# One VectorE step moved ahead of another at the end of each turn of an attention kernel

## The diff under test

Two steps of VectorE at a turn's end are exchanged. `finish_c11` of the next pair's quarter 0 comes first, `low_parts` of tile `j + 2`, quarter 0, second. In the last turn there is no next pair, and the list stays the same there; 13 of the 14 turns are touched. No instruction is added or taken away, and the other engines' lists stay as they are.

```diff
                 finish_c12(i, v, 3)
                 finish_c22(i, v, 3)
-                low_parts(i, j + 2, 0)
                 if more:
                     finish_c11(i, v + 1, 0)
+                low_parts(i, j + 2, 0)
                 finish_c21(i, v, 3)
                 low_parts(i, j + 2, 1)
```

## The program it belongs to

```python
def _L0_gnn_ref(H, A, W_Q, W_K, W_V):      # H 4096x256, A 4096x4096, W 256x256
    scale = 1.0 / jnp.sqrt(jnp.asarray(H.shape[1], dtype=H.dtype))
    HQ = H @ W_Q
    HK = H @ W_K
    scores = jnp.einsum('nd,md->nm', HQ, HK)
    scores = scores * A * scale
    attn = jax.nn.softmax(scores, axis=1)
    return attn @ (H @ W_V)

h = jnp.maximum(_layernorm(x, axis=-1), 0.0)
x = x + _L0_gnn_ref(h, adj, L0_gnn_W_Q, L0_gnn_W_K, L0_gnn_W_V)
```

## The kernel as it stood

| what | value |
|---|---|
| time, three runs | 714.69, 715.94, 718.3 us |
| the profiled execution | 714.43 us, its span 712.7 us |
| TensorE (PE) busy | 687.7 us, 96% |
| VectorE (DVE) busy | 495.8 us, 70% |
| ScalarE (ACT) busy | 431.8 us, 61% |
| granted TensorE clock, mean | 0.999 |

### Profiler output for the unedited kernel

The page is one execution under the profiler, slowest core; times in us unless marked ns, Lnnn a source line. Parts: engine busy times, 40 slices in busy tenths (PEclk is TensorE's granted clock), DMA queues, the critical chain, the costliest instruction groups (busy, mean ns, idle before and its releaser), DMA issues. The chain is left out here.

```text
span 712.7 us, 12017 instructions
## 1 busy us (share of the span) xinstructions
PE 687.7 (96%) x3904; PEld 380.8 (53%) x3904; DVE 495.8 (70%) x1008; ACT 431.8 (61%) x665; POOL 149.4 (21%) x157
## 2 busy tenths in 40 slices
PE   5899989999999999999999999999999999999986
PEld 4675545555555555555555555555555555555543
DVE  7967555677776676677676766777667667777753
ACT  6766515756574667656665576657565775666582
POOL 1599980303002030302003030301103030200000
PEclk9999999999999999999999999999999999999999
DMA  9924964989999999999999999989999999997576
GB/s 317 357 94 98 210 173 129 207 222 206 233 221 221 208 226 218 211 220 220 220 234 235 202 213 226 229 206 219 225 210 229 221 214 219 224 201 150 125 173 137
DMA packets 298968, 147.92 MB, mean 208 GB/s; under 512 B 269504, under 2 KB 282560, under 8 KB 298944
## 3 DMA queue, kind: packets, MB, share of 16 engines
q1 hardware_dynamic: 298944, 147.62, 91.9%
HBM read 76.28 MB, written 4.19 MB: 113 GB/s over the span
## 5 line engine op out<-in xcount | busy, mean ns | idle before, releaser
L542 PE MATMUL ps_o<-v_hl,parts_t 128*128 128x512 f16 x1024 | 345.9, 380 | 5.5 <-DMA parts_t<-parts 5.5
L544 PE MATMUL ps_o<-v_hl,parts_t 128*128 128x256 f16 x1024 | 279.3, 273 | 0.0
L1012 DVE TENSOR_TENSOR parts<-prob,parts 128x1024 f16<-128x1024 f32 x128 | 163.5, 1278 | 136.0 <-ACT parts L785 136.0
L542 PEld LDWEIGHTS ps_o<-v_hl,parts_t 128*128 128x128 f16 x1024 | 100.0, 98 | 126.4 <-DMA parts_t<-parts 7.5
L775 ACT ACTIVATE prob<-prob,exp_bias,exp_scale 128x1024 f32<-128x1024 f32 x128 | 158.7, 1240 | 1.1
L785 ACT CAST parts<-prob 128x1024 f16<-128x1024 f32 x128 | 133.9, 1046 | 22.1 <-DMA parts_t<-parts 19.3
L819 ACT COPY ps_s<-ps_s 128x512 f32<-128x512 f32 x56 | 31.9, 570 | 184.5 <-DVE p_max L976 179.7
L976 DVE CUSTOM_DVE_ANT_0 prob<-ps_s,prob,p_max 128x512 f32<-128x512 f32 x154 | 114.9, 747 | 24.8 <-issue 18.5
L544 PEld LDWEIGHTS ps_o<-v_hl,parts_t 128*128 128x128 f16 x1024 | 100.1, 98 | 35.0
L377 POOL TENSOR_TENSOR gf<-gf 128x128 f32<-128x128 f32 x14 | 7.4, 530 | 446.0 <-ACT gf L793 446.0
L483 PE MATMUL ps_s<-ht_hi,ga 128*128 128x512 f16 x168 | 63.9, 380 | 4.0 <-DVE p_max L976 2.1
(11 more groups left out here) (126 smaller groups left out, 806.8 us busy)
## 6 DMA issues: line engine op xcount, KB each, us to landing
prob<-in_adj_dram SPq DMA_DIRECT2D x128, 512.0 KB, 4.6
x_out<-in_x_dram SPq DMA_DIRECT2D x32, 128.0 KB, 4.2
out_dram<-x_out SPq DMA_DIRECT2D x32, 128.0 KB, 4.2
prob<-in_x_dram SPq DMA_DIRECT2D x7, 512.0 KB, 8.0
parts_t<-parts SPq DMA_TRANSPOSE x128, 4.7
prob<-in_x_dram SPq DMA_DIRECT2D x2, 256.0 KB, 2.9
w_in<-in_L_gnn_W_Q_dram SPq DMA_DIRECT2D x1, 256.0 KB, 4.2
w_in<-in_L_gnn_W_K_dram SPq DMA_DIRECT2D x1, 256.0 KB, 4.5
```

Of the source, the lines that this page charges most:

```text
L542: nc.tensor.matmul(ps_o[:, j % 2, :], parts_t[:, q, 0, col, :], v_hl[:, m, :], start=(m == 0), stop=False)
L544: last = nc.tensor.matmul(ps_o[:, j % 2, 0:D], parts_t[:, q, 1, col, :], v_hl[:, m, 0:D], start=False, stop=(m == TILES - 1))
L1012: nc.vector.tensor_tensor(parts[:, q % 2, 1, :], prob[:, j % ABUFS, q * PAIR:(q + 1) * PAIR], parts[:, q % 2, 0, :], ALU.subtract).then_in ...
```

## Forecast, written ahead of the run

TensorE was taken to bound the kernel, busy 49.83 of 50 us in the steady part. Removing its waits for bank A, 2.1 us, from 715.94 us gave 713.8 us, with a range of 711.8 to 716.6 us.

## Timing with the edit

Run time stayed within half a per cent, down by 0.32%.

The changed kernel takes 713.1 us and the kernel before 715.79 us (medians of 18 runs each), a ratio of 0.9968 with an interval of 0.9956 to 0.998. That is 2.7 us by the medians, between 1.4 and 3.1 us by the interval. The profiled execution took 712.97 us, its span is 711.2 us.

What follows compares the result with a forecast made beforehand.

Steps and rivals of the forecast that it cites:

- no change beyond 0.5% as the likeliest case: Whole kernel: time stays within 0.5%, chance 0.85; faster by over 0.5% had 0.1, slower by over 0.5% had 0.05.
- TensorE's wait for bank A: At the turn's end: TensorE's first matmul waits for VectorE's scaling, 12 times, 2.1 us in all; the change removes it.
- The scaling fits into the idle time: VectorE at the turn's end, idle for 1.26 us: scaling starts near 314.9 us, takes 0.68 us; low part stays at 316.11 us.
- What VectorE gains beyond that: VectorE behind the low part: following work begins about 0.6 us earlier per turn, worth nothing as TensorE is without a wait.
- The sum, 13 turns at 0.17 us or 2.1 us: TensorE at turns' ends: 13 turns at 0.17 us idle are 2.2 us, of which the profile shows 2.1 us.
- its way to a slower kernel: Other turns: scaling delays the low part, TensorE waits 0.3 us for its late transpose, about 720 us; slower chance 0.05.

## Looking back

### Why the prediction was right, and where a term was too small

The forecast was 713.8 us, from 711.8 to 716.6, with no change beyond 0.5% as the likeliest case. The kernel took 713.1 us against 715.79 us, ratio 0.9968 (0.9956 to 0.998).

- **The cause is TensorE's wait for bank A, at the end of 13 turns.** TensorE may write this PSUM bank again only when VectorE has scaled the next pair's first quadrant out of it, and this scaling stood behind a low part (the float16 remainder of a softmax quarter) that itself waited for ScalarE. In the kernel before, the step to the product took 0.44 us per turn (0.28 us in the last); with the change it takes 0.11 us. Over the steady part, from the first to the last product into PSUM bank E, that is 4.2 us. The rest of the steady part, without these steps and the waits for transposes, is 553.0 to 553.1 us in seven traces of six kernels, so nothing else in it changed. With the scaling put one step later than it had been, the step took 1.12 us, the steady part was 8.3 us longer, and the kernel took 722.62 us, 1.007 times the kernel before beside it (717.76 us), although the scaling of the old pair came as early as in the changed kernel. With the change and an added wait of TensorE at the same place, all of VectorE's earlier work kept, the steps lost 7.5 us and the kernel took 718.29 us, 1.0 times the kernel before (0.998 to 1.0021): no gain was left. That time alone would not prove it, as the changed kernel beside it measured 0.9989 (0.996 to 1.0017).
- **The scaling fits into the idle time: right.** The prediction had it start near 314.9 us and end about 0.4 us before the low part could begin. In the changed kernel it starts 0.68 us after the scaling ahead of it, and VectorE is still idle for 0.65 us before the low part (0.4 us was forecast), which begins at the same distance from the turn's end as before.
- **What VectorE gains beyond that is worth nothing: right, though not for the reason given.** Its step behind the low part begins 0.61 us earlier per turn, as forecast. With half of the adjacency loads left out the two orders differ by 4.3 us in the steady part (557.3 and 553.0 us), and 4.2 us of it are the steps ahead of bank A's product, so next to nothing is left for VectorE's earlier work. The reason in the prediction was that TensorE would then be without a wait. That did not hold: the changed kernel still loses 0.7 us to late transposes in one trace of the steady part and 6.3 us in another.
- **The sum, 13 turns at 0.17 us or 2.1 us, was mis-sized: the loss was 0.33 us per turn.** The prediction took the idle time in the bracket for the loss. The matmul ahead of it is recorded as 0.27 us long, though the next one follows after 0.11 us where nothing waits, so 0.16 us of each wait lay hidden under the record. The Trainium skill, "TensorE: Matmul & The Clock Gate", section "Single matmul latency", has a formula for a single bf16 matmul at the full clock, which for 256 columns gives an estimate of (398 + 256) / 2.4, that is 273 ns. The records of the float16 matmuls here are 273 ns long too, but as their ends are modelled, that agreement is no second measurement. In the steady part the change saved 4.0 us (557.7 to 553.7), which is 4.2 us at these steps less some 0.3 us more for transposes, and 4.3 us with half of the adjacency loads left out (557.3 to 553.0).
- **The time shows 2.7 us of the gain, so the number came out near the forecast partly by luck.** The gain was forecast at half its size, and part of the true gain did not reach the time, for which the prediction had no term.
- **Late transposes are one such loss.** A second trace of the changed kernel has 6 waits of TensorE for them between 130 and 665 us, 3.8 us by the brackets and 6.3 us by the starts over the steady part, which is 559.5 us long. In the first trace it is 0.7 us, and 0.4 us in the one trace of the kernel before. That execution took 714.43 us, while runs of the same kernel took up to 720.52 us, so how much of this loss the old order has, and how much comes with the new one, is not shown. The prediction named late transposes as its way to a slower kernel, but through a low part pushed back; it is not pushed back, TensorE only asks sooner.
- **The loss goes away with lighter DMA traffic.** With half of the adjacency loads left out a transpose lands after 3.7 us in place of 4.7 to 5.7 us (medians), TensorE waits for none in the steady part, and the same change of order brings 3.5 us (714.68 to 711.17), with runs of the two orders that do not overlap. The ratio of these medians, 0.9951, lies just outside the interval of the first comparison, but the two comparisons were not run side by side, so that the time gains more with light loads is likely and not shown. That a kernel with more idle time of TensorE at every turn's end hides late transposes is not shown either: the slower order of 722.62 us lost nothing to them in its one trace and its five runs lie within 1.4 us, but the kernel with the added wait lost 2.0 us to them and its ten runs spread over 5.3 us.
- **The kernel's end differed between the two profiled executions, and no link to the change is shown.** It took 49.7 us before and 51.4 us after. Among five traces of other kernels and a second one of the changed kernel it ranges from 50.3 to 51.5 us; in most of these traces the granted clock falls there, to between 0.66 and 0.78 in a window of 5 us, with the old order and light loads too (0.70), but not in the kernel before and not in the second trace of the changed kernel. The change has no instruction there. The mean granted clock of the whole execution was 0.998 and 0.999 in the two traces without the fall and 0.995 to 0.998 in those with it. It was 0.997 or less in 22 of 39 further executions of the kernel before and in 18 of 27 of the changed kernel, with a median of 0.997 in both. So the fall is likely common with the old order too, and its trace is one of the executions without it. A small effect of the order on it is not excluded.
- **How the missing 1.3 us (4.0 less 2.7) come about in the medians is open.** Each trace shows one execution, and late transposes vary between executions of the same kernel by more than that. The second comparison of the changed kernel gave 0.9989 (0.996 to 1.0017), too wide to tell 2.7 us from 3.5 us, or from nothing.

### What to carry to other kernels

The cost of a short wait of TensorE is read from the starts on both sides of it, less the usual distance of two matmuls; here the bracket showed half of it. An engine that works in order and waits at one step should be given, ahead of that step, whatever is ready and wanted by the busiest engine: it costs no instruction and delays nothing as long as it fits the idle time. When a wait of the busiest engine is taken away, look at what it asks for next: here it was transposes, which landed after 3.7 us with half of the adjacency loads and after 4.7 to 5.7 us with all of them, so that a gain that one trace shows in full can be lost in another execution of the same kernel.

### What the runs showed that was not expected

- In the kernel with an added wait of TensorE, the wait made the step 0.95 to 0.99 us long in five of the six turns where it stood at the end of the hardware loop's body (0.72 us in the last of them), and 0.50 us where it stood between the two halves of the body. Why was not tested.
- In the old order, one chunk of value products put ahead of bank A's product, and so asked for 1.3 us sooner, was enough to run into late transposes: 12 waits, 10.1 us, where the kernel before had 5 waits and 5.5 us.
- With half of the adjacency loads left out (DMA share 0.68 in place of about 1.0 in the steady part) the time of the old order hardly moved (714.68 us against 715.44 us, ratio 0.999, 0.9976 to 1.0003), and the new order was 3.5 us faster than it.
- After idle times of some 2.5 us near the end TensorE ran a few microseconds at the lower clock (0.69 in one 5 us window), while the kernel before came through the same kind of wait at 1.00.
